# First feed-forward of a four-stage block: routed tiles of one expert each, in place of all eight experts on every row

## The edit

The tile loop of ffn0 goes. All 16 tiles are normalised first, stored to a DRAM table and transposed in pairs for the logits; then one batched chain on VectorE, with small bf16 matmuls that count rows, gives each row a place in an order sorted by expert, where each expert's rows are padded to whole tiles of 128 (at most 16 + 8 - 1 = 23 tiles). GpSimd gathers the rows of each of the 23 tiles by an indirect DMA through a ring of four buffers; PE transposes the tile and multiplies it, in plain fp32, with one expert, whose number it reads from SBUF into a register. The result is copied from PSUM and stored to a second DRAM table. When all are stored, 16 indirect DMAs bring the rows back in their old order and VectorE adds them to the state, weighed with the gate. The bias still comes from a matmul, now of the one-hot rows. Semaphores of earlier blocks are cleared and used again.

```diff
--- before.py
+++ after.py
@@ -46,6 +46,7 @@
 PARTS = 4
 KV_LOADS = 9
 AHEAD = 3
+SLOTS = T + E0 - 1
 class Shared:
@@ -84,6 +85,12 @@
             body(slots * i + k, i, k)
     for k in range(n - slots, n):
         body(k, n // slots - 1, k % slots)
+def clear(eng, spent):
+    for s in spent:
+        eng.sem_clear(s)
 def apart(eng):
...
             turn_out(B - 1, 1)
 def ffn0(nc, g, a):
     with ExitStack() as ctx:
         def sb(name, shape, dt=F32):
             return ctx.enter_context(nc.sbuf_tensor(name, shape, dt))
@@ -713,262 +725,331 @@
         def sem(name):
             return ctx.enter_context(nc.semaphore(name))
+        RING0, PAIRS, TE = 4, T // 2, T * E0
         ew = g.ew.rearrange("p (k e d) -> p k e d", k=2, e=E0)
         rw = g.rw.rearrange("p (k e) -> p k e", k=2)
         eb, rb = g.eb, g.rb
...
+        y = sb("y0", [P, T, D])
+        yt = sb("yt0", [P, 2, 4, P])
...
+        hott = sb("hott0", [E0, 2, 4 * P], F32R)
+        eb_hi, eb_lo = sb("eb_hi0", [E0, D], F32R), sb("eb_lo0", [E0, D], F32R)
+        xg = sb("xg0", [P, RING0, D])
+        xt = sb("xt0", [P, 2, 2, P])
+        o = sb("o0", [P, RING0, D])
+        back = sb("back0", [P, RING0, D])
...
+        gathered, o_out, came_back = [[sem(f"f_{n}{s}") for s in range(RING0)] for n in ("gathered", "o_out", "came_back")]
         ps = g.ps
...
+        LOGIT, RANK, LIST, HOTT = 2, 3, 4, 2
+        TURN, OUT, BIAS = (0, 1), (5, 6), (7, 3)
         block = ctx.enter_context(nc.Block())
         @block.sync
         def _(sp):
+            for n in range(4):
+                sp.wait_ge(y_ready, 4 * n + 4)
+                sp.dma_start(g.y_dram[4 * n * P:4 * (n + 1) * P, :].rearrange("(t p) d -> p t d", p=P),
+                             y[:, 4 * n:4 * n + 4, :]).then_inc(y_out, 16)
             for b in (0, 1):
                 sp.dma_start(g.ctx_t[:, b, :, :], a["ctx_t"][b, :, :].rearrange("(k p) q -> p k q", p=P)
                              ).then_inc(g.ctx_loaded[b], 16)
                 sp.dma_start(g.maskrow[:, b, :], a["maskrow"][:, b * S:(b + 1) * S].partition_broadcast(P)
                              ).then_inc(g.ctx_loaded[b], 16)
+            for j in range(SLOTS):
+                sp.wait_ge(o_kept, j + 1)
+                sp.dma_start(g.o_dram[j * P:(j + 1) * P, :], o[:, j % RING0, :]).then_inc(o_out[j % RING0], 16)
+            clear(sp, g.spent)
         @block.gpsimd
         def _(pool):
...
+            nc.gpsimd.iota(iota_row[:, :], [[1, P]], 0, 0, allow_small_or_imprecise_dtypes=True).then_inc(made, 1)
+            nc.gpsimd.iota(iota_tile[:, :], [[1, SLOTS]], 0, 0, allow_small_or_imprecise_dtypes=True).then_inc(made, 1)
+            nc.gpsimd.iota(first_of[:, :], [[-1, E0]], E0, 0, allow_small_or_imprecise_dtypes=True).then_inc(made, 1)
+            nc.gpsimd.memset(zero[:, :], 0.0).then_inc(made, 1)
+            nc.gpsimd.memset(before[:, :, :], 1.0).then_inc(made, 1)
+            pool.wait_ge(made, 5)
+            nc.gpsimd.affine_select(out=before[:, :, :], in_=before[:, :, :], compare_op=ALU.is_ge, fill=0.0,
+                                    base=-1, pattern=[[1, E0], [-1, E0]], channel_multiplier=0).then_inc(made, 1)
+            def gather(j):
+                s = j % RING0
+                if j >= RING0:
+                    pool.wait_ge(rows_turned, j - RING0 + 1)
+                    apart(pool)
+                pool.indirect_dma_start(xg[:, s, :], None, g.y_dram,
+                                        bass.IndirectOffsetOnAxis(ap=lists[:, j:j + 1], axis=0)).then_inc(gathered[s], 16)
+            def bring_back(t):
+                s = t % RING0
+                if t >= RING0:
+                    pool.wait_ge(x_done, t - RING0 + 1)
+                    apart(pool)
+                pool.indirect_dma_start(back[:, s, :], None, g.o_dram,
+                                        bass.IndirectOffsetOnAxis(ap=pos[:, t:t + 1], axis=0)).then_inc(came_back[s], 16)
+            pool.wait_ge(y_out, 64)
+            apart(pool)
+            pool.wait_ge(lists_ready, 1)
+            apart(pool)
+            for j in range(SLOTS):
+                gather(j)
+            for s in range(RING0):
+                pool.wait_ge(o_out[s], 16 * len(range(s, SLOTS, RING0)))
                 apart(pool)
...
+            for t in range(T):
+                bring_back(t)
         @block.vector
         def _(dve):
             scale_of_rows(dve, g, 1)
...
+            ch = Chain(dve, chain, 20)
+            for t in range(T):
+                dve.tensor_scalar(y[:, t, :], g.x[:, t, :], g.mv[:, t:t + 1, 0], g.rstd[:, t:t + 1], ALU.subtract, ALU.mult
+                                  ).then_inc(y_ready, 1)
+            def over_tiles(v):
+                return v.unsqueeze(1).broadcast_to([P, T, E0])
+            def over_experts(v):
+                return v.unsqueeze(2).broadcast_to([P, T, E0])
+            dve.wait_ge(made, 6)
+            dve.wait_ge(lg_ready, PAIRS)
+            ch.link(dve.tensor_tensor(lg[:, :, :], ps[:, LOGIT, 0:TE].rearrange("p (t e) -> p t e", e=E0), over_tiles(rb), ALU.add))
+            ch.link(dve.tensor_reduce(top[:, :], lg[:, :, :], AX.X, ALU.max))
+            dve.tensor_tensor(below[:, :, :], lg[:, :, :], over_experts(top[:, :]), ALU.subtract).then_inc(below_ready, 1)
+            dve.wait_ge(below_ready, 1)
+            ch.link(dve.scalar_tensor_tensor(order[:, :, :], below[:, :, :], 0.0, over_tiles(first_of[:, :]), ALU.is_equal, ALU.mult))
+            ch.link(dve.tensor_reduce(first[:, :], order[:, :, :], AX.X, ALU.max))
+            dve.tensor_tensor(hot[:, :, :], order[:, :, :], over_experts(first[:, :]), ALU.is_equal).then_inc(hot_ready, 1)
+            dve.wait_ge(hot_ready, 1)
+            dve.tensor_copy(hotf[:, :, :], hot[:, :, :]).then_inc(hotf_ready, 1)
+            dve.wait_ge(ex_ready, 1)
+            ch.link(dve.tensor_reduce(total[:, :], ex[:, :, :], AX.X, ALU.add))
+            ch.link(dve.reciprocal(gate[:, :], total[:, :]))
+            dve.wait_ge(ranked, 1)
+            ch.link(dve.tensor_scalar(count[:, :], ps[:, RANK, TE:TE + E0], float(P - 1), None, ALU.add))
+            ch.link(dve.tensor_scalar(tiles[:, :], count[:, :], 7, None, ALU.logical_shift_right))
+            ch.link(dve.tensor_tensor(sums[:, :, :], before[:, :, :], tiles[:, :].unsqueeze(1).broadcast_to([P, E0, E0]), ALU.mult))
+            ch.link(dve.tensor_reduce(start[:, :], sums[:, :, :], AX.X, ALU.add))
+            ch.link(dve.scalar_tensor_tensor(place[:, :, :], over_tiles(start[:, :]), float(P),
+                                             ps[:, RANK, 0:TE].rearrange("p (t e) -> p t e", e=E0), ALU.mult, ALU.add))
+            ch.link(dve.tensor_tensor(place[:, :, :], place[:, :, :], hot[:, :, :], ALU.mult))
+            ch.link(dve.tensor_reduce(first[:, :], place[:, :, :], AX.X, ALU.add))
+            ch.link(dve.tensor_copy(pos[:, :], first[:, :]))
+            dve.tensor_scalar(low[:, :], pos[:, :], P - 1, None, ALU.bitwise_and)
+            ch.link(dve.tensor_scalar(tile_of[:, :], pos[:, :], 7, None, ALU.logical_shift_right))
+            ch.link(dve.tensor_tensor(tile_hot[:, :, :], iota_tile[:, :].unsqueeze(1).broadcast_to([P, T, SLOTS]),
+                                      tile_of[:, :].unsqueeze(2).broadcast_to([P, T, SLOTS]), ALU.is_equal))
+            dve.tensor_scalar(digits[:, :, 0, :], tile_hot[:, :, :], g.iota_p[:, 0:1], None, ALU.mult)
+            dve.tensor_tensor(digits[:, :, 1, :], tile_hot[:, :, :], iota_row[:, 0:T].unsqueeze(2).broadcast_to([P, T, SLOTS]),
+                              ALU.mult).then_inc(digits_ready, 1)
+            for m in range(4):
+                t = slice(4 * m, 4 * m + 4)
+                dve.tensor_tensor(rows_hot[:, t, :], iota_row[:, :].unsqueeze(1).broadcast_to([P, 4, P]),
+                                  low[:, t].unsqueeze(2).broadcast_to([P, 4, P]), ALU.is_equal).then_inc(hot_rows, 1)
+            dve.wait_ge(listed, 1)
+            ch.link(dve.tensor_copy(tile_hot[:, 0:2, :], ps[:, LIST, 0:2 * SLOTS].rearrange("p (n s) -> p n s", n=2)))
+            dve.scalar_tensor_tensor(lists[:, :], tile_hot[:, 1, :], float(P), tile_hot[:, 0, :], ALU.mult, ALU.add
+                                     ).then_inc(lists_ready, 1)
+            ch.link(dve.tensor_tensor(reached[:, :, :], iota_tile[0:1, :].unsqueeze(2).broadcast_to([1, SLOTS, E0]),
+                                      start[0:1, :].unsqueeze(1).broadcast_to([1, SLOTS, E0]), ALU.is_ge))
+            ch.link(dve.tensor_reduce(owner[:, :], reached[:, :, :], AX.X, ALU.add))
+            dve.tensor_scalar(owner_i[:, :], owner[:, :], -1.0, None, ALU.add).then_inc(owner_ready, 1)
+            ch.link(dve.tensor_scalar(gate[:, :], gate[:, :], g.tg[:, 1:2], None, ALU.mult))
+            dve.wait_ge(eb_split, 1)
+            dve.tensor_tensor(eb_lo[:, :], eb[:, :], eb_hi[:, :].bitcast(F32), ALU.subtract).then_inc(eb_split, 1)
+            ch.end()
+            def keep_out(j):
```

(256 more changed lines are left out.)

24 lines of the change are left out of this document (removed).

## What the kernel has to compute

```python
def _L0_ffn_ref(x, router_w, router_b, expert_w, expert_b):   # x is the layernorm of the state
    xt = x.reshape(b * s, h)                                   # 2048 x 256
    logits = xt @ router_w + router_b                          # 8 experts
    probs = jax.nn.softmax(logits, axis=-1)
    gate = jnp.max(probs, axis=-1)
    idx = jnp.argmax(probs, axis=-1)
    out_all = jnp.einsum('th,ehd->ted', xt, expert_w) + expert_b[None, :, :]
    e_out = jnp.take_along_axis(out_all, idx[:, None, None], axis=1)[:, 0, :]
    return (gate[:, None] * e_out).reshape(b, s, h)
...
x = x + jnp.tanh(g_ffn[0]) * _L0_ffn_ref(_layernorm(x), ...)
```

## The kernel as it stood

| | us |
|---|---|
| median of 3 runs | 1313.31 (1310.46 to 1313.98) |
| profiled execution, span | 1311.3 |
| busy in it: PE, VectorE, ScalarE, GpSimd | 1187.1, 761.0, 543.3, 552.2 |

### Its profile

How to read it: one execution, slowest core, us unless ns; L and a number is a source line. 1 busy time by engine, 2 the same in 40 slices (tenths; PEclk the granted TensorE clock), 3 DMA queues, 4 the chain that set the end, 5 groups by cost and what they waited for, 6 DMA issues and landing times. The chain is left out here.

```text
span 1311.3 us, 27715 instructions
## 1 busy us (share of the span) xinstructions
PE 1187.1 (91%) x9550; PEld 1033.2 (79%) x9550; DVE 761.0 (58%) x1759; ACT 543.3 (41%) x930; POOL 552.2 (42%) x714
## 2 busy tenths in 40 slices
PE   1898969998899986999789999999999999999993
PEld 0455537776687845999679999999999999999992
DVE  4677747785577667898534454544545445445441
ACT  1566741111343433777334444343444433434330
POOL 4344112221242444333221655554555556455644
PEclk9999979999999987999889999999999999999997
DMA  7422110004666516111077988888888888898822
GB/s 197 139 45 44 23 41 1 0 0 94 166 162 166 142 41 238 38 37 36 26 268 250 308 274 290 278 271 289 276 298 281 272 291 272 274 305 276 290 41 26
DMA packets 92932, 221.74 MB, mean 169 GB/s; under 512 B 15297, under 2 KB 64441, under 8 KB 92474
## 3 DMA queue, kind: packets, MB, share of 16 engines
q1 hardware_dynamic: 68986, 192.01, 43.3%
q0 software_dynamic: 19712, 24.79, 9.3%
q10 hardware_dynamic: 4160, 4.00, 1.1%
HBM read 197.75 MB, written 24.12 MB: 169 GB/s over the span
## 5 line engine op out<-in xcount | busy, mean ns | idle before, releaser
L2310 PE MATMUL ps<-xt,wring 128*128 128x160 f32 x3072 | 442.0, 301 | 0.7 <-ACT xt L2243 0.7
L2310 PEld LDWEIGHTS ps<-xt,wring 128*128 128x128 f32 x3072 | 423.5, 191 | 7.7 <-issue 6.6
L2177 DVE TENSOR_TENSOR gt<-ps,sil 128x384 f32<-128x384 f32 x128 | 71.0, 555 | 324.5 <-ACT sil L2250 324.5
L2127 POOL DMA_INDIRECT out<-za,to_a x64 | 102.2, 1596 | 202.7 <-DVE zq L2208 93.1
L2250 ACT ACTIVATE sil<-ps 128x480 f32<-128x480 f32 x128 | 73.1, 571 | 260.4 <-PE ps L2310 260.4
L121 PE MATMUL ps<-w_hi,gt_hi 128*128 128x256 f32 x384 | 115.3, 300 | 0.0
L121 PE MATMUL ps<-w_lo,gt_hi 128*128 128x256 f32 x384 | 108.4, 282 | 0.0
L121 PE MATMUL ps<-w_hi,gt_lo 128*128 128x256 f32 x384 | 108.4, 282 | 0.0
L2265 ACT ACTIVATE gt_hi<-gt 128x384 fp32r<-128x384 f32 x128 | 67.0, 524 | 95.8 <-DVE gr L2178 95.8
L415 DVE TENSOR_REDUCE qpad<-ps 128x2 f32<-128x512 f32 x128 | 83.7, 688 | 32.8 <-PE ps L594 32.2
L2130 POOL DMA_INDIRECT out<-zq,to_b x64 | 85.7, 1340 | 19.5 <-issue 19.5
(11 more groups left out here) (265 smaller groups left out, 2520.0 us busy)
## 6 DMA issues: line engine op xcount, KB each, us to landing
wring<-in_experts SPq DMA_DIRECT2D x148, 768.0 KB, 5.7
w2x<-in_experts SPq DMA_DIRECT2D x32, 768.0 KB, 7.6
wring<-in_experts SPq DMA_DIRECT2D x16, 576.0 KB, 6.8
ks<-k_dram SPq DMA_DIRECT2D x24, 256.0 KB
qs<-q_dram SPq DMA_DIRECT2D x24, 256.0 KB
k_dram<-kparts SPq DMA_DIRECT2D x8, 512.0 KB, 2.9
q_dram<-qparts SPq DMA_DIRECT2D x8, 512.0 KB, 4.0
ctx_t<-in_ctx_t ACTq DMA_DIRECT2D x6, 512.0 KB, 5.4
```

Of the source, the lines that this page charges most:

```text
L2127: pool.indirect_dma_start(a["out"], bass.IndirectOffsetOnAxis(ap=to_a[:, s % 2:s % 2 + 1], axis=0), za[:, s, :], None, compute_op=ALU.add) ...
L2177: dve.tensor_tensor(gt[:, s % 2, f, :], up[:, :, 0:P], sil[:, h, :, 0:P], ALU.mult)
L2310: ins = pe.matmul(ps[:, UP + 2 * h + n, f * CAP:(f + 1) * CAP], w1[s % RING][:, d, c:c + P], xt[:, s, d, :], start=(d == 0), stop=(d == 1))
```

## A guess before measuring

PE was taken to bound the changed stage; its new chain of 3 + 19 + 15 + 4 + 46 + 25 = 112 us against 124 gains 12 us, giving 1301 us, between 1281 and 1328 us.

## Timing with the edit

Run time went down by 1.4%.

The changed kernel takes 1296.54 us (median, 1290.75 to 1297.00) against 1313.64 us: 0.9856 of the time before, 95% interval 0.9835 to 0.9876, or 17.1 us less.

The account below looks back on a forecast made before the run.

Parts of the forecast that it names:

- the seven eighths of the prediction: First feed-forward's expert arithmetic on PE: the change takes away 7/8 of it.
- the whole stage lies on the path: First feed-forward: all engines leave the block together, so all its 124 us count in the program's time.
- The old stage: First feed-forward before the change: 124 us, some 8 us ahead of the first add, then 16 tiles at 7.2 us.
- The new stage: Changed first feed-forward: a chain of phases in place of overlapped work, 112 us in sum.
- scales: Start of the changed stage: scales take 3 us as before.
- normalise, transpose, logits: Changed stage, no longer hidden behind expert matmuls: 64 logits weight loads at 207 ns are 13 us, with transposes 19 us.
- batched routing: Changed stage: some thirty small VectorE operations in a row with two bursts of counting matmuls, 15 us.
- first landing: Changed stage, ahead of the tiles: the first gather lands after 3.9 us, summed as 4 us.
- 23 tiles: Changed stage's tile loop: PE sets the pace at 2.0 us per tile, 46 us; GpSimd needs 1.04 us each.
- storing, bringing back, adding: End of changed stage: last store, 16 gathers at 1.04 us, a last landing of 3.9 us, final add: 25 us.
- the register read of the expert's number: Tile loop on PE: a cost no row prices, allowed for within the 2.0 us per tile.
- The way to slower that the prediction named: Tile loop: stalled PE queue or lower clock makes a tile 3.2 us, 28 us more, 1329 us; slower given 0.26.

## Looking back

### Why the prediction was right

**The main cause.** The change takes more than four fifths of the expert arithmetic (23 products of a tile with an expert in place of 128; the seven eighths of the prediction left the padded tiles out) out of a stage that PE bound, and nothing else fills that time up again: the stage falls from 128.2 to 104.5 us, and the program from 1313.6 to 1296.5 us. Window of that stage in the kernel before (us, busy (records) of PE, PEld, DVE, ACT, POOL, granted clock, DMA share, GB/s):

```profile
182.00:306.00 124.00, 119.14 (x526) 93.21 (x526) 92.80 (x259) 23.82 (x83) 31.11 (x80) 0.94 0.02 6
```

With one of eight experts for every row and nothing of the sorting, the old stage took 91.0 us. So the arithmetic, with the seven adds per tile that go with it, was worth some 37 us, and probably more, since that loop had a granted clock of 0.50 throughout. The sorted stage is 13.5 us longer than this unsorted loop. The simpler product is not the gain: in the kernel before, six fp32r matmuls that start 0.23 us apart serve two experts, 0.69 us for one, and the plain fp32 product takes 0.96 us. Some 7 of the 23.7 us saved in the stage did not arrive at the end of the program.

**That the whole stage lies on the path** held. All engines leave the block together, and the next stage's first key matmul moved from 306.5 to 282.0 us.

**The old stage** had been put at 124 us, 8 of them ahead of the first add of an expert's result, and took 128.2. The term that was short is that time ahead of the first add: 11.3 us measured (178.4 to 189.7), since the scales, the weight rounding and the first tile's routing stand in a row there. Part of the rest is chance of one execution. From its start to the last add the stage took 126.8 us in the profile of the kernel before, but 123.6 and 123.7 us in the traces of the two delayed kernels, whose code is the same up to there; the clock from 193 to 198 us was 0.50 in the first and 1.00 in the other two. So some 3 of the 23.7 us may not be the change's.

**The new stage** had been put at 112 us, as a chain of six phases that nothing hides, and took 104.5. Phase by phase, in us:

| | predicted | measured |
|---|---|---|
| scales | 3 | 2.0 |
| normalise, transpose, logits | 19 | 21.0 |
| batched routing | 15 | 11.2 |
| first landing | 4 | 3.0 |
| 23 tiles | 46 | 41.3 |
| storing, bringing back, adding | 25 | 26.1 |

The logits were the one part of the front that came out dearer. PE worked there without a gap at half clock:

```profile
184.00:200.00 16.00, 16.00 (x80) 16.00 (x80) 0.70 (x3) 4.87 (x7) 0.00 (x0) 0.50 0.57 167
L975 PEld LDWEIGHTS ps<-rw,yt 128*128 128x128 f32 x64 | 14.5, 333 | 0.2 <-ACT yt L940 0.2
```

A weight load shows 333 ns where the prediction took 207 from the kernel before, but the loads overlap: the 64 keep PE's weight path busy for 14.5 us, against 13 priced. The clock is the likely reason, as the same loads show 322 ns at 0.50 in the kernel before with one expert; no run has this phase at full clock. The routing was cheaper than its estimate: a batched VectorE operation over all 16 tiles and 8 experts takes 0.29 us, and VectorE was busy 9.24 of 11 us. The tile loop was cheaper because the register read of the expert's number, for which 2.0 us per tile had left room, does not show. At full clock one tile runs into the next in 1.66 us, with no idle time of PE between them. Timeline of PE in the changed kernel (start, duration):

```profile
222.88 0.44 PE L1018 MATMUL ps<-ident,xg 128*128 128x128 f32 x2
223.16 1.03 PE L1038 MATMUL ps<-wring,xt 128*128 x4
224.12 0.38 PE L1030 MATMUL ps<-eb_hi,hott 8*128 8x256 f32 x1
224.34 0.27 PE L1031 MATMUL ps<-eb_lo,hott 8*128 8x256 f32 x1
224.54 0.44 PE L1018 MATMUL ps<-ident,xg 128*128 128x128 f32 x2
```

The way to slower that the prediction named, a tile at 3.2 us by a stalled queue or a slow clock, did not come. The clock was low only for the first tiles, and behind them the gathers keep ahead of PE, which is busy 38.63 of the 44 us from 212 to 256 and was granted 0.91 on average. The last phase came out near its 25 us by two misses that partly cancel: the prediction took the 1.04 us of a gather as its pace, and the gathers start 1.25 us apart, while the last one landed after 2.9 us instead of 3.9.

**What the prediction left out** is that the stages behind would lose time. The old stage was priced 4.2 us too short and the new one 7.5 us too long, and both made the gain look smaller: the stage saved 23.7 us where 12 had been forecast; 8 us of losses behind it, against 0.9 us of an earlier start, brought the profiled gain back to 16.4 us. The mechanism was the one forecast, but that 1301 us came so near 1296.5 is luck, since these misses partly cancel.

**Of those losses one part is shown.** Once the tiles are done PE is idle for 26 us, and the next stage starts at half clock: 7.1 us to its first query copy instead of 4.2. A delay of 27 us with PE idle, put into the kernel before, makes it 5.9 us; the same delay with PE busy keeps 4.2 us. In the changed kernel with PE busy while the rows come back it is 4.2 us again. Of this slower start 1.5 to 2.2 us reach the end of the second attention: 196.1 us against 194.6 with PE kept busy in the changed kernel, and 196.1 against 193.9 behind the two delays (193.3 in the kernel before). The Trainium skill, page "TensorE: Matmul & The Clock Gate", section "What's actually happening", says that the default state is throttled and that activity releases the throttle. The two delays agree with it, with 0.56 granted in the idle one and 1.00 in the busy one; the logits do not, where PE was at work throughout and stayed at 0.50.

**The rest is not settled.** The routing stage behind the second attention took 3.2 us longer (154.2 to 157.4), with the granted clock at 0.91 on average instead of 0.93. Some 1.3 us of it lie at its end, where 8.5 us at a granted clock of 0.80 stand against 7.2 us at 1.00. The kernel before took 155.3 us there with an idle delay and 155.1 with a busy one, so an idle PE ahead of the second attention does not explain it; the changed kernel with PE kept busy took 154.7, and no run tells whether that is the cure or the chance of one execution. The tail of 33.3 us against 31.4 is not the change's: the kernel before with a mere delay in its first feed-forward has 33.3 us as well.

**What sorting still costs.** The largest part is the way out of the sorted order, 26.1 us in which PE does nothing. It is paced by GpSimd, whose 16 gathers start every 1.25 us: 0.95 us each and 0.30 us in between. Timeline of the changed kernel:

```profile
262.21 0.94 POOL L824 DMA_INDIRECT back<-o_dram,pos  x1 [0.30 <-DVE x_state L925]
...
263.45 0.95 POOL L824 DMA_INDIRECT back<-o_dram,pos  x1 [0.30 <-issue]
...
264.71 0.95 POOL L824 DMA_INDIRECT back<-o_dram,pos  x1 [0.30 <-issue]
```

The Trainium skill, page "GPSIMD Engine Reference", section "Key points", calls GpSimd the only option for indirect and gather DMAs, so by that page the pace cannot be split among engines; no run here tries another one. That a faster way back would give the time was not tried either.

### What to carry to other kernels

A change that replaces overlapped arithmetic with a chain of phases is priced phase by phase: here some 37 us of arithmetic went, and 13.5 us came back as logits, sorting and gathers that nothing hides. Then ask what each engine does while it waits, since an idle PE of some 26 us ahead of a stage boundary cost 1.5 to 2.2 us in the stage behind it. Price both versions of a stage from the same markers, first and last start, rather than one from a span and the other from a sum. And where two traces are compared stage by stage, look at how much the same code differs between traces: here up to 3 us in one stage, with the granted clock.

### What was not expected of the hardware

PE showed work in 20.23 of 22 us during the logits and was still granted 0.50 throughout. In the kernel before with one expert only it was busy 71.05 of 89 us and granted 0.50 for all of them. Yet in the kernel before with a delay in which PE repeats an unread matmul, it was busy 24.98 of 27 us and kept the 1.00 that it had come with. A high busy share in the records did not by itself go with the full clock.

Picking the expert's weights by a number read into a register cost PE no visible time: beside the 92 records of the 46 product matmuls stand 46 register operations of 46 ns, and the tiles follow without a gap.
